# A vision tower on one NeuronCore: second attention and second MoE reordered, three small jobs moved from POOL

## The chip, the cores and the metric

The kernel runs on one core of a Trainium2 chip. The metric is the device time of one execution, in microseconds. Three runs of the kernel before gave 543.36, 541.69 and 552.29 us, with a median of 543.36 us.

## The reference, cut to what matters

Sixteen images are cut into 49 patches each, embedded into 256 features (the stream `h`), and go through two layers. Each layer is an attention and a mixture of experts (MoE). Only layer 1, the second one, is touched by the change.

```python
h = tok(x)                                   # (16 images, 49 rows, 256)
h = h + attn0(layernorm(h)); h = h + moe0(layernorm(h))     # layer 0, 32 experts, top 8
x = layernorm(h)                             # layer 1, attention
Q, K, V = x @ wq + bq, x @ wk + bk, x @ wv + bv
Q, K, V = (y.reshape(B * H, S, D) for y in (Q, K, V))       # 16 heads of 16, by a plain reshape
ctx = softmax(Q K^T / 4) V                   # then reshaped back to (B, S, 256)
out = ctx @ wo + bo + x
h = h + (out - mean) * rsqrt(var + eps) * gamma + beta
x = layernorm(h)                             # layer 1, MoE
scores = sigmoid(x @ router_weight.T)        # 8 experts, the better of 2 groups, top 2
comb = weights of the chosen two, normalised
h = h + sum_e comb[e] * (silu(x @ w_gate[e]) * (x @ w_up[e])) @ w_down[e]
      + (silu(x @ sw_gate) * (x @ sw_up)) @ sw_down         # the shared expert, no weight
```

The reshape of Q, K and V does not follow the heads: it takes 16 values at a stretch from the flat memory of an image. [...]

## The kernel before, in words

The 16 images are 8 tiles of two images (`TILES` = 8), with two images side by side on 128 partitions. Every engine runs its own program, written out by hand, and the engines meet on semaphores. Nothing is scheduled automatically: the order of the lines in each engine's section is the order of execution.

The second attention is a software pipeline over the tiles. A pass `t` of the loop works on several tiles at once:

- tile `t`: `combine(t)` adds the eight gathered expert rows of layer 0 to the stream (DVE, L935). Then `new_rows` normalises it into `N` (L956), `turn_rows1` transposes it (PE, L1681), `project_queries` and `project_keys_and_values` multiply it by the weights (PE, L1480, `wqkv`), and `add_qkv_bias` adds the bias (DVE, L964). SyncE (SP in the profile) writes the result out in `store_qkv` (L557).
- tile `t-1`: SP reads Q and K back in their new shape (L571, four transfers) and V (L580, four). PE transposes them (`turn_queries_and_keys`, L1700). DVE builds the masked key pairs (`key_pairs`, L971), PE scores (`score_pairs`), and DVE subtracts the maximum (L981, L986).
- tile `t-2`: ScalarE (ACT) takes exponentials (L1279). PE transposes them (`turn_probs1`, L1722), ACT copies them (L1283), PE multiplies by V (`attend`), and DVE divides by the sums (`scale_heads`, L993 and L994). SP writes the context out (`move_results`, L586), waits until it has landed, and reads it back as rows (`load_results`, L594).
- tile `t-3`: PE transposes those rows (`turn_results`, L1739) and multiplies them by `wo` (`project_results`). DVE adds the residual (`add_residual`, L1000), which holds `N + bo1`, then normalises, scales and adds to the stream (L1007, L1013), and normalises again (`final_rows`, L1020).
- tile `t-4`: PE transposes (`turn_final_rows`, L1751) and routes; ACT copies; POOL (GpSimd) takes the low halves (`split_rows`, L1424).

POOL gathers the expert rows of a tile with eight indirect transfers (L1394). In the same loop it makes `N + bo1` (L1416), adds `beta` to the stream (L1417) and does `split_rows`.

In the second MoE every matrix is split into a high and a low part, and each product is three products. The token axis has two halves `h`, and the routed experts follow the shared one, so there are nine experts and 18 pairs of `gate_up` (PE, L1480, 12 products of 392 columns) and `down` (PE, L1801, 12 products of 256 columns). The sums of `down` gather in four PSUM banks that ACT has cleared before (L1330). Between the two, ACT takes silu and the high half, and DVE the weight, the product and the low half (L1135, L1113, L1115). The weights of the experts come from DVE's routing chain (L1063 to L1103), are transposed by PE (L1811), written out and spread over all partitions by SP (L615, L622). At the end DVE adds the four banks to the stream (L1141) and SP stores the output (L636).

Of the kernel before, what the change touches and what calls it, by code (L numbers as in the profile page):

```python
# [115 lines left out]
def vit_tower(nc, dram, out):  # L116
    ctx = ExitStack()
    with ctx:
# [128 lines left out]
        residual = [sb(f"residual{n}", [P, D]) for n in range(3)]  # L247
# [153 lines left out]
        residual_ready = sem("residual_ready")  # L401
# [6 lines left out]
        sums_cleared = sem("sums_cleared")  # L408
# [43 lines left out]
        def _(sp):  # L452
# [166 lines left out]
            def spread_weights(n):  # L619

                at = bass.ds(n * (2 * TOKENS), 2 * TOKENS)
# [3 lines left out]
            spread_weights(0)  # L625
            with sp.Fori(0, (E1 - 4) // 2) as i:
                sp.wait_ge(comb_loaded, i * 16 + 16)
                spread_weights(i + 1)
# [3 lines left out]
            spread_weights(E1 // 2 - 1)  # L632
# [5 lines left out]
            sp.wait_ge(out_stored, 32)  # L638
# [6 lines left out]
        def _(ve):  # L645
# [274 lines left out]
            def combine(t):  # L920
# [4 lines left out]
                if t > 0:  # L925
                    ve.wait_ge(gathered[t % 3], 16 * TOP0 * (t // 3 + (1 if t % 3 else 0)))
                for k in reversed(range(TOP0)):
# [11 lines left out]
                steps.wait()  # L939
                steps.do(nc.vector.tensor_tensor(stream, stream, other, ALU.add))  # L940
                ve.sem_inc(combined, 1)
# [9 lines left out]
            def new_rows(t):  # L951
                ve.wait_ge(root_n, t + 1)
                if t >= 2:
                    ve.wait_ge(residual_ready, t - 1)
                steps.do(nc.vector.reciprocal(rstd_n[:], dev_n[:]))
                nc.vector.tensor_scalar(N[t % 2][:], H[:, t, :], moments_n[:, 0:1], rstd_n[:], ALU.subtract, ALU.mult  # L956
# [40 lines left out]
            def add_residual(t):  # L997
                ve.wait_ge(projected1, t + 1)
                ve.wait_ge(residual_ready, t + 1)
                ins = nc.vector.tensor_tensor(Z[t % 2][:], psum[:, 3, D:2 * D], residual[t % 3][:], ALU.add)  # L1000
                steps.do(ins)
                ve.sem_inc(z_ready, 1)
# [20 lines left out]
            for t in range(TILES + 3):  # L1023
                if among(t):
                    combine(t)
                if among(t - 3):
                    add_residual(t - 3)
                if among(t):
                    row_stats(H[:, t, :], stats_n)
# [853 lines left out]
```

## Time and profile before

| what | value |
|---|---|
| median of three runs | 543.36 us |
| the profiled execution's own time | 546.58 us |
| its span, first to last instruction | 544.8 us |
| mean granted TensorE clock | 0.851 |
| PE busy | 404.5 us, 74% |
| DVE busy | 363.7 us, 67% |
| ACT, POOL busy | 250.0 us, 242.6 us |
| second attention, first bias add to last | 301.26 to 417.73 us |
| last bias add to the first product of the second MoE | 417.73 to 458.88 us |
| second MoE, to the last `down` | 458.88 to 534.73 us |
| last adds and output | 534.76 to 544.8 us |

The busy shares are averages over stages with different limits. The chain that ended last is 49% PE, 23% DVE and 13% DMA over the whole program. In the second attention it runs through transfers, PE and DVE in turn; in the second MoE it is almost all PE. A row of a timeline gives the start in us from the beginning of the span, the length in us, and the instruction; an `x12` at the end says that twelve in a row were merged.

### The profile page before, as it was taken

How to read it: one execution, taken by the hardware profiler on the slowest of the kernel's cores; microseconds unless marked ns; L12 is line 12 of the kernel's file. 1: busy time of each engine (PE TensorE's matmuls, PEld its weight loads, DVE VectorE, ACT ScalarE, POOL GpSimd, SP SyncE). 2: the span in 40 equal slices, each digit the busy share in tenths (PEclk: the TensorE clock that was granted, in tenths of full speed). 3: DMA queues.
4: the chain of work that ended last, by engine and by line, in shares of the span. 5: the costliest groups of instructions: out<-in, count | busy, mean ns of one | idle time of the engine just before them, and what ended most of it. 6: DMA issues, size and time to landing. Idle time of an engine off the chain costs nothing.

```text
span 544.8 us, 9913 instructions
## 1 busy us (share of the span) xinstructions
PE 404.5 (74%) x3253; PEld 357.4 (66%) x3253; DVE 363.7 (67%) x849; ACT 250.0 (46%) x491; POOL 242.6 (45%) x243
## 2 busy tenths in 40 slices
PE   5899989885368999999963266574678435889991
PEld 4778877664168999999952145454456325779991
DVE  5767767764569999999982464679875334454542
ACT  1245555544327888888840043344555425122230
POOL 0103665665554445445477788856101221234410
PEclk9999989985559999999995677788887566899998
DMA  8996111111166999999854747664443420143101
GB/s 284 406 412 228 65 57 50 54 60 53 59 205 190 311 326 319 314 319 317 293 191 134 132 108 131 111 116 83 66 67 59 45 61 13 63 141 118 63 0 59
DMA packets 102238, 82.85 MB, mean 152 GB/s; under 512 B 69406, under 2 KB 74942, under 8 KB 102078
## 3 DMA queue, kind: packets, MB, share of 16 engines
q1 hardware_dynamic: 96062, 69.58, 43.5%
q0 software_dynamic: 6144, 12.87, 7.9%
q8 instruction: 17, 0.28, 0.2%
q14 instruction: 15, 0.12, 0.1%
HBM read 56.40 MB, written 29.94 MB: 158 GB/s over the span
## 4 chain that ended last, share of the span: by engine, by line
PE 49%; DVE 23%; DMA 13%; issue 6%; SPq 3%; ACT 3%; DVEq 0%; POOL 0%; POOLq 0%; ACTq 0%
PE psum L1480 36%; DMA work<-qkv_flat 4%; PE psum L1801 4%; DMA qkv_flat<-work 3%; SPq L571 2%; DVE y_rows L868 2%; PE psum L1622 2%; PE psum L1700 2%; PE psum L1528 1%; DMA gate_w<-in_gate_w 1%; DVE work L964 1%; DVE N_low L873 1%; PE psum L1491 1%; DVE work L860 1%; DVE H L935 1%
## 5 line engine op out<-in xcount | busy, mean ns | idle before, releaser
L1368 POOL DMA_INDIRECT expert_rows<-row,slots x64 | 63.2, 987 | 51.1 <-issue 26.6
L1480 PE MATMUL psum<-N_high,w_high 128*128 128x256 f32 (+1 forms) x264 | 83.3, 315 | 3.3 <-DVE N_low L873 2.2
L1375 POOL TENSOR_TENSOR w_low<-gu_w,w_high 128x768 fp32r<-128x768 f32 x30 | 55.7, 1856 | 60.6 <-ACT w_high L1194 60.6
L1480 PE MATMUL psum<-N_low,w_high 128*128 128x256 f32 (+1 forms) x264 | 80.6, 305 | 0.0
L1480 PE MATMUL psum<-N_high,w_low 128*128 128x256 f32 (+1 forms) x264 | 80.2, 304 | 0.0
L1394 POOL DMA_INDIRECT spare<-expert_results,used_slots x48 | 49.2, 1024 | 19.0 <-issue 12.5
L1480 PEld LDWEIGHTS psum<-N_high,w_high 128*128 128x128 f32 x264 | 51.7, 196 | 3.8 <-issue 3.6
L1480 PEld LDWEIGHTS psum<-N_high,w_low 128*128 128x128 f32 x264 | 51.6, 195 | 0.0
L1480 PEld LDWEIGHTS psum<-N_low,w_high 128*128 128x128 f32 x264 | 51.5, 195 | 0.0
L1152 ACT ACT_TABLE_LOAD x35 | 44.9, 1283 | 9.4 <-DMA tok_b<-in_tok_b 8.7
L1480 PE MATMUL psum<-wqkv,NT 128*128 128x256 f32 x96 | 37.5, 551 | 0.5 <-ACT NT L1271 0.5
L1480 PE MATMUL psum<-dn_high,hid_high 128*128 128x256 f32 x128 | 35.2, 286 | 1.8 <-DVE dn_low L886 1.8
L1480 PE MATMUL psum<-dn_low,hid_high 128*128 128x256 f32 x128 | 34.8, 282 | 0.0
L1681 PE MATMUL psum<-const,N 128*128 128x128 f32 x16 | 4.7, 390 | 37.2 <-DVE N L956 37.2
L1480 PEld LDWEIGHTS psum<-NT,spare 128*128 128x128 f32 x256 | 29.7, 192 | 1.4 <-ACT NT L1163 0.8
L1480 PEld LDWEIGHTS psum<-wqkv,NT 128*128 128x128 f32 x96 | 25.9, 288 | 6.9 <-issue 1.4
L1480 PE MATMUL psum<-NT,spare 128*128 128x98 f32 x256 | 29.9, 273 | 0.6 <-DMA gate_w<-in_gate_w 0.6
L1194 ACT CAST w_high<-gu_w 128x768 fp32r<-128x768 f32 x32 | 26.6, 834 | 5.6 <-DMA gu_w<-in_gu_w 5.0
L1681 PEld LDWEIGHTS psum<-const,N 128*128 128x128 f32 x16 | 2.0, 178 | 38.6 <-DVE N L956 26.5
L1433 POOL CAST w_high<-gu_w 128x512 fp32r<-128x512 f32 (+1 forms) x18 | 9.5, 528 | 39.8 <-PE psum L1801 26.6
L1622 PE MATMUL psum<-const,xrows 128*128 128x128 f32 x128 | 20.6, 286 | 8.9 <-DMA xrows<-expert_rows 8.9
L1238 ACT CAST hid_high<-work 128x512 fp32r<-128x512 f32 x32 | 19.9, 622 | 15.2 <-DVE work L860 15.0
(223 smaller groups left out, 1090.4 us busy)
## 6 DMA issues: line engine op xcount, KB each, us to landing
gu_w<-in_gu_w SPq DMA_DIRECT2D x32, 384.0 KB, 4.2
expert_rows<-zeros SPq DMA_DIRECT2D x2, 4096.0 KB, 23.0
dn_w<-in_dn_w SPq DMA_DIRECT2D x32, 256.0 KB, 3.5
xrows<-expert_rows SPq DMA_DIRECT2D x32, 256.0 KB, 3.8
expert_results<-y_rows SPq DMA_DIRECT2D x32, 256.0 KB, 3.6
gu_w<-in_w SPq DMA_DIRECT2D x9, 384.0 KB, 3.7
room<-comb_flat SPq DMA_DIRECT2D x4, 784.0 KB, 4.5
qkv_flat<-work SPq DMA_DIRECT2D x8, 384.0 KB, 2.6
```

Of the source, the lines that this page charges most:

```text
L571: sp.dma_start(QK_rows[t % 2][SLOT * im:SLOT * im + SLOT, n, :].rearrange("q (h d) -> q h d", d=HD), head_rows(t, im, n)).then_inc(qk_load ...
L868: nc.vector.tensor_copy(y_rows[u][:].rearrange("p c f -> p (c f)"), bank(u, 3)).then_inc(y_ready, 1)
L1152: nc.scalar.activation(table_of[:, n:n + 1], cols("eps"), function)
L1194: nc.scalar.copy(gu_high[u][:], gu_w[u][:].rearrange("p k n -> p (k n)")).then_inc(gu_high_ready, 1)
L1238: nc.scalar.copy(hid_high[u], hid[u]).then_inc(hid_high_ready, 1)
L1368: pool.indirect_dma_start(table, bass.IndirectOffsetOnAxis(ap=slots[:, t, k:k + 1], axis=0), row[t % 2][:], None, bounds_check=E0 * ROWS - ...
L1375: nc.gpsimd.tensor_tensor(gu_low[u][:], gu_w[u][:].rearrange("p k n -> p (k n)"), gu_high[u][:].bitcast(F32), ALU.subtract).then_inc(gu_lo ...
L1394: pool.indirect_dma_start(gathered_rows[t % 3][:, k, :], None, results[0:rows, :], bass.IndirectOffsetOnAxis(ap=used_slots[:, t, k:k + 1], ...
L1480: mm = nc.tensor.matmul(dst, a, b, start=(n == 0), stop=(n == len(terms) - 1))
L1622: mm = nc.tensor.transpose(bank(u, 0)[:, f * CAP + c * P:f * CAP + (c + 1) * P], xrows[u][:, c, f * P:(f + 1) * P], cols("ident"))
L1700: mm = nc.tensor.transpose(psum[:, 2 + n, g * P:(g + 1) * P], QK_rows[t % 2][:, n, g * P:(g + 1) * P], cols("ident"))
L1801: mm = nc.tensor.matmul(psum[:, 4 + at // 2, (at % 2) * D:(at % 2 + 1) * D], a, b, start=False, stop=True, skip_group_check=True)
```

## The change

The attention loop gets another order on each engine. On PE, `turn_rows1` comes first, `project_keys_and_values` comes before `score_pairs`, and `turn_results` and `project_results` are at the end of pass `t` for tile `t-2`, where they were in the middle of the next pass. On DVE, `combine` works one tile ahead (`t+1`), the normalisation of tile `t` starts the pass right behind `add_residual`, and the passes over the scores come after the bias add. ACT and SP follow; SP's order differs only for the last two tiles, where the context goes out ahead of the values' loads.

POOL keeps only the gathers, the zeroing of `hid1` and the splitting of weights. `beta` is added by DVE, `split_rows` is done by DVE, and `bo1` is added by PE as a third product inside `project_results`, so that `N` itself (three buffers now) is the residual.

In the second MoE the shared expert moves from the first place to the second. The first is now routed expert 0, whose hidden rows are not weighted: DVE adds its `down` result to the stream with the weight as a scalar (`add_first_expert`). `down` of the first two experts starts its banks with the first product, so ACT clears nothing. DVE works the first experts' products in between the steps of its routing chain. The output leaves in three pieces instead of one.

```diff
@@ SP, second attention
                 if among(t - 1):
                     load_queries_and_keys(t - 1)
+                    if among(t + 1):
+                        load_values(t - 1)
+                if among(t - 2):
+                    move_results(t - 2)
+                if among(t - 1) and not among(t + 1):
                     load_values(t - 1)
                 if among(t - 2):
-                    move_results(t - 2)
                     load_results(t - 2)
@@ SP, the output
-            sp.wait_ge(final_ready, TILES // 2)
-            for im in range(2):
-                sp.dma_start(out.rearrange("(t i) q f -> i q t f", i=2)[im],
-                             H[SLOT * im:SLOT * im + S, :, :]).then_inc(out_stored, 16)
+            for pairs, lo, hi in ((2, 0, 4), (3, 4, 6), (4, 6, 8)):
+                sp.wait_ge(final_ready, pairs)
+                for im in range(2):
+                    sp.dma_start(out.rearrange("(t i) q f -> i q t f", i=2)[im, :, lo:hi, :],
+                                 H[SLOT * im:SLOT * im + S, lo:hi, :]).then_inc(out_stored, 16)
@@ DVE, residual without POOL
-                ve.wait_ge(residual_ready, t + 1)
-                ins = nc.vector.tensor_tensor(Z[t % 2][:], psum[:, 3, D:2 * D], residual[t % 3][:], ALU.add)
+                nc.vector.tensor_tensor(Z[t % 2][:], psum[:, 3, D:2 * D], N1[t % 3][:], ALU.add).then_inc(z_ready, 1)
@@ DVE, first expert
+            def add_first_expert(h):
+
+                ve.wait_ge(down1_done, h + 1)
+                for t in range(HT * h, HT * (h + 1)):
+                    ins = nc.vector.scalar_tensor_tensor(H[:, t, :], psum[:, 4 + t // 2, (t % 2) * D:(t % 2 + 1) * D],
+                                                         comb1[:, 0, t:t + 1], H[:, t, :], ALU.mult, ALU.add)
+                ins.then_inc(first_added, 1)
@@ ACT, no clearing
-            for b in range(4, 8):
-                ins = nc.scalar.copy(psum[:, b, :], zeros[:, 0:psum.shape[2]])
-            ins.then_inc(sums_cleared, 1)
@@ POOL
-                if among(t + 3):
-                    gather(t + 3)
-                if among(t):
-                    residual_rows(t)
-                if among(t - 4):
-                    split_rows(t - 4)
+            for t in range(-1, TILES + 4):
+                if among(t + 4) and t + 4 > 2:
+                    gather(t + 4)
@@ PE, project_results
-                product(psum[:, 3, D:2 * D], [(CXT1[t % 2][:, g, :], wo1[:, g, :]) for g in range(KD)]).then_inc(projected1, 1)
+                product(psum[:, 3, D:2 * D], [(CXT1[t % 2][:, g, :], wo1[:, g, :]) for g in range(KD)]
+                        + [(ones, bo1[0:1, :])]).then_inc(projected1, 1)
@@ PE, start of the second MoE
             gate_up(0, 0)
             gate_up(0, 1)
             pe.wait_ge(hid1_ready, 1)
+            down(0, 0, alone=True)
+            pe.wait_ge(down1_split, 2)
+            gate_up(1, 0)
+            pe.wait_ge(hid1_ready, 2)
             pe.wait_ge(comb_ready, 1)
-            nc.tensor.transpose(psum[0:E1 * TILES, 0, 0:P], comb1[:].rearrange("p e t -> p (e t)"), cols("ident")
+            nc.tensor.transpose(psum[0:E1 * TILES, 2, 0:P], comb1[:].rearrange("p e t -> p (e t)"), cols("ident")
                                 ).then_inc(comb_turned, 1)
-            pe.wait_ge(sums_cleared, 1)
-            down(0, 0)
+            down(0, 1, alone=True)
             pe.wait_ge(comb_copied, 1)
```

The first place is one pass of PE's loop in the middle of the second attention. First the kernel before; `PR` are the probabilities, `y_rows` the context read back, `row` the final rows, `work` the Q and K read back, and the score products read `room` and `QK`.

```order
L1722 MATMUL psum<-const,PR 128x128 x8
L1739 MATMUL psum<-const,y_rows 128x128 x2
L1751 MATMUL psum<-const,row 128x128 x2
L1480 MATMUL psum<-wo,CXT 128x256 x2
L1480 MATMUL psum<-router_w,CXT 128x8 x2
L1480 MATMUL psum<-VB,PRT 64x34 x16
L1681 MATMUL psum<-const,N 128x128 x2
L1700 MATMUL psum<-const,work 128x128 x4
L1480 MATMUL psum<-wqkv,NT 128x256 x2
L1480 MATMUL psum<-room,QK 64x98 x16
L1480 MATMUL psum<-wqkv,NT 128x256 x4
```

The same pass of PE in the changed kernel.

```order
L1702 MATMUL psum<-const,N 128x128 x2
L1743 MATMUL psum<-const,PR 128x128 x8
L1774 MATMUL psum<-const,row 128x128 x2
L1501 MATMUL psum<-wqkv,NT 128x256 x2
L1501 MATMUL psum<-router_w,CXT 128x8 x2
L1501 MATMUL psum<-VB,PRT 64x34 x16
L1721 MATMUL psum<-const,work 128x128 x4
L1501 MATMUL psum<-wqkv,NT 128x256 x4
L1501 MATMUL psum<-room,QK 64x98 x16
L1760 MATMUL psum<-const,y_rows 128x128 x2
L1501 MATMUL psum<-wo,CXT 128x256 x2
L1501 MATMUL psum<-bo,const 128x256
```

The keys' and values' product moved ahead of the scores; the work on `y_rows` moved to the end of the pass, with one product more, and the normalised rows' transposes to its start.

The second place is DVE at the turn from one pass to the next in the changed kernel: the bias add of tile `t`, the score passes of `t-1`, and then the start of the next pass.

```order
L966 TENSOR_TENSOR work<-psum,bqkv 128x768
L1016 RECIPROCAL rstd_h<-dev_h 128x1
L1019 TENSOR_SCALAR row<-H,moments_h,rstd_h 128x256
L983 TENSOR_REDUCE top<-psum 128x16
L988 TENSOR_TENSOR room<-psum,top 128x784
L1001 TENSOR_TENSOR Z<-psum,N 128x256
L957 RECIPROCAL rstd_n<-dev_n 128x1
L958 TENSOR_SCALAR N<-H,moments_n,rstd_n 128x256
L949 BN_STATS stats_z<-Z 128x6
```

Before, the bias add ended the pass, and `combine` came between it and the residual's add; now the add into `Z` is what the next tile's normalisation stands behind.

The third place is DVE at the start of the second MoE in the changed kernel, from the sorting of the router's scores on; `silu<-silu,psum` is the hidden product and `hid_low` the low half.

```order
L1132 MAX sorted<-choice 128x8 x8
L1107 TENSOR_TENSOR silu<-silu,psum 128x392
L1137 MAX_INDEX index<-sorted,choice 128x8 x8
L1113 TENSOR_TENSOR hid_low<-silu,hid_high 128x8x49
L1140 CAST index1f<-index 128x16
L1144 TENSOR_TENSOR picks<-const,index1f 128x128
L1146 TENSOR_TENSOR picked<-picks,sig 128x128
L1148 TENSOR_REDUCE weight<-picked 128x16
L1107 TENSOR_TENSOR silu<-silu,psum 128x392
```

Before, both hidden products stood behind the whole routing chain; now the first one and its low half lie inside it.

## Rows read from the trace of the kernel before

**Rows 1.** Chain of waits, second attention: start us, length us, what.
```profile
288.42 3.22 DMA spare<-expert_results,used_slots
...
302.24 3.00 DMA qkv_flat<-work
...
312.02 1.12 PE psum L1700 x4
...
337.37 2.73 DMA qkv_flat<-work
...
346.42 1.12 PE psum L1700 x4
...
417.73 0.97 DVE work L964
```

**Rows 2.** SP's timeline, contexts out and back, early and last tile.
```profile
346.21 1.60 SPq L586 DMA_DIRECT2D ctx_flat<-CX  x2
351.17 0.62 SPq L594 DMA_DIRECT2D y_rows<-ctx_flat  x2
...
441.81 0.99 SPq L586 DMA_DIRECT2D ctx_flat<-CX  x2
445.66 0.62 SPq L594 DMA_DIRECT2D y_rows<-ctx_flat  x2
```

**Rows 3.** Chain of waits, second MoE.
```profile
457.80 0.17 ACT logits L1302
...
468.66 0.44 PE psum L1811
...
481.63 2.15 PE psum L1480 x12
483.78 1.40 PE psum L1801 x12
...
533.04 1.69 PE psum L1801 x12
```

**Rows 4.** DVE's timeline: `combine` from first to last, and the stream's add twice.
```profile
402.19 0.34 DVE L932 TENSOR_SCALAR spare<-spare,weights 128x256 f32<-128x256 f32 x1
...
405.35 0.42 DVE L940 TENSOR_TENSOR H<-H,spare 128x256 f32<-128x256 f32 x1
...
439.87 1.29 DVE L1013 SCALAR_TENSOR_TENSOR H<-Z,rstd_z,H 128x256 f32<-128x256 f32 x1
...
453.17 0.48 DVE L1013 SCALAR_TENSOR_TENSOR H<-Z,rstd_z,H 128x256 f32<-128x256 f32 x1
```

**Rows 5.** PE's timeline in a pass at the full clock.
```profile
402.26 1.09 PE L1722 MATMUL psum<-const,PR 128*128 128x128 f32 x8 [0.98 <-ACT PR L1279]
...
405.77 1.13 PE L1480 MATMUL psum<-VB,PRT 128*64 128x34 f32 x32
```

**Rows 6.** PE's timeline behind the last bias add, at half clock.
```profile
432.73 1.97 PE L1722 MATMUL psum<-const,PR 128*128 128x128 f32 x8 [3.43 <-ACT PR L1279]
...
437.88 1.13 PE L1480 MATMUL psum<-VB,PRT 128*64 128x34 f32 x32
447.86 0.69 PE L1739 MATMUL psum<-const,y_rows 128*128 128x128 f32 x2 [8.85 <-DMA y_rows<-ctx_flat]
...
449.01 2.07 PE L1480 MATMUL psum<-wo,CXT 128*128 128x256 f32 x4
```

**Rows 7.** Busy time by stretch; PEclk is the granted clock, 1.00 is full.
```profile
393.00:399.80 6.80, 5.36 (x45) 3.71 (x46) 3.45 (x8) 2.53 (x5) 2.24 (x4) 0.50 0.52 45
399.80:410.20 10.40, 6.25 (x61) 4.68 (x59) 9.66 (x26) 5.34 (x12) 1.35 (x2) 0.99 0.44 76
```

**Rows 8.** POOL's timeline, a gather and a split of weights.
```profile
295.15 1.00 POOL L1394 DMA_INDIRECT spare<-expert_results,used_slots  x1 [0.30 <-issue]
...
439.56 1.32 POOL L1435 TENSOR_TENSOR w_low<-gu_w,w_high 128x512 fp32r<-128x512 f32 x1
```

**Rows 9.** Stretch of the output transfer; last columns are clock, DMA share, GB/s.
```profile
538.00:543.60 5.60, 0.00 (x0) 0.00 (x0) 0.00 (x0) 0.00 (x0) 0.00 (x0) 0.66 0.44 140
```

More of the change, by code:

```diff
@@ L246, in vit_tower @@
         CXT1 = two("CXT1", [P, KD, P])
-        residual = [sb(f"residual{n}", [P, D]) for n in range(3)]
+        N1 = N + [sb("N2", [P, D])]
         stats_n, stats_z, stats_h = (sb(f"stats_{x}", [P, 6]) for x in "nzh")
@@ L924, in combine @@
                 other = rows[TOP0 - 1]
-                if t > 0:
+                if t > 0 and TOP0 - 1 in ranks:
                     ve.wait_ge(gathered[t % 3], 16 * TOP0 * (t // 3 + (1 if t % 3 else 0)))
-                for k in reversed(range(TOP0)):
+                for k in ranks:
                     if t == 0:
@@ L938, in combine @@
                         steps.wait_but_newest()
-                steps.wait()
-                steps.do(nc.vector.tensor_tensor(stream, stream, other, ALU.add))
-                ve.sem_inc(combined, 1)
+                if 0 in ranks:
+                    steps.wait()
+                    nc.vector.tensor_tensor(stream, stream, other, ALU.add).then_inc(combined, 1)
             def row_stats(src, stats):
@@ L1028, in _ @@
                 if among(t):
-                    row_stats(H[:, t, :], stats_n)
+                    new_rows(t)
                 if among(t - 3):
+                    ve.wait_ge(z_ready, t - 2)
                     row_stats(Z[(t - 3) % 2][:], stats_z)
                 if among(t):
+                    steps.mark(nc.vector.tensor_tensor(H[:, t, :], H[:, t, :], beta[:], ALU.add))
+                if among(t + 1):
+                    combine(t + 1, (7, 6))
+                if among(t - 3):
+                    if not among(t + 1):
+                        steps.wait()
+                    moments_of(stats_z, moments_z, var_z)
+                if among(t + 1):
+                    combine(t + 1, (5, 4, 3, 2, 1, 0))
+                if among(t - 2):
+                    scale_heads(t - 2)
+                if among(t - 4):
+                    split_rows(t - 4)
+                if among(t - 3):
+                    scale_residual(t - 3)
+                    finish_stream(t - 3)
+                if among(t + 1):
+                    ve.wait_ge(combined, t + 2)
+                    row_stats(H[:, t + 1, :], stats_n)
+                if among(t - 3):
+                    (steps.wait_but_newest if among(t + 1) else steps.wait)()
+                    row_stats(H[:, t - 3, :], stats_h)
+                if among(t + 1):
                     (steps.wait_but_newest if among(t - 3) else steps.wait)()
@@ new lines, in _ @@
+            hidden_low(1, 1)
+            steps.wait()
+            ve.sem_inc(comb_ready, 1)
+            ve.wait_ge(comb_turned, 1)
+            nc.vector.tensor_copy(comb_T[:], psum[0:E1 * TILES, 2, 0:P]).then_inc(comb_copied, 1)
+            for h in range(2):
+                add_first_expert(h)
+                ve.wait_ge(silu1_ready, h + 3)
+                hidden_product(h + 2, h)
+                hidden_low(h + 2, h)
+            ve.wait_ge(comb_loaded, 16)
+            for h in range(2):
+                weighted_hidden(h + 4, h, comb_b[:, TOKENS + h * HALF:TOKENS + (h + 1) * HALF])
@@ L1799, in down @@
                     x_high, x_low = (x[:, t, :, :].rearrange("p i q -> p (i q)") for x in (hid1_high[h], hid1_low[h]))
[L1800 removed]
+                    for n, (a, b) in enumerate(three(x_high, x_low, w_high, w_low)):
                         mm = nc.tensor.matmul(psum[:, 4 + at // 2, (at % 2) * D:(at % 2 + 1) * D], a, b,
[L1802 removed]
+                                              start=alone and n == 0 and at % 2 == 0, stop=True, skip_group_check=True)
                 mm.then_inc(down1_done, 1)
```

217 lines of the change are left out of this document (104 added, 113 removed).

## The prediction, made before the changed kernel ran

> **What bounds the kernel now.** I read the chain of waits first. In the second attention it goes round once a tile, the same way each time: SP stores Q, K, V, the store lands, Q and K come back, PE transposes them. From a store to these transposes it is 9.8 us for tile 0 and 9.05 us for tile 2; then PE works off the rest of its pass, the scores ahead of the keys' and values' product, and DVE's bias add closes the circle [rows 1]. The store of tile 2 starts at 337.37, and the bias add of tile 7 at 417.73, so its store at 418.72: five tiles in 81.35 us, **16.3 us each**. SP's timeline shows a second round trip, of the contexts: from the first issue out to the first issue back 4.96 us while gathers are in flight, 3.85 us when it is alone [rows 2]; from the issue back to PE's transposes 2.2 us [rows 2, 4]. In this order it lies beside the first circle and costs nothing except behind the last tile. The second MoE is PE's alone: `gate_up` of one half 2.15 us, `down` 1.40 us, one behind the other [rows 3].
>
> **The attention loop, part by part.** The circle through Q and K gets shorter: the product of keys and values no longer stands behind the scores, and the score passes of DVE no longer ahead of the bias add. It would close in 9.05 + 1.1 (transposes) + 1.9 to 3.5 (the product) + 1.0 (add) = 13 to 14.7 us. But another circle closes now. DVE starts a pass with `add_residual(t-3)`, and behind it on the same engine stands the normalisation of tile `t`; behind that, PE's `turn_rows1(t)`; behind that on PE, the transposes of the probabilities of `t-2`, its `attend`, its `scale_heads`, the contexts' round trip, and `project_results(t-2)`, which the next `add_residual` waits for. I call the start of `add_residual(t)` A(t) and lay out the circle from A(0) on:
> - A to the start of the transposes of the probabilities: 1.0 us for add and normalisation (an estimate: three DVE steps of at most 0.42 [rows 4]), and 0.2 to 0.4 for two transposes: 1.2 to 1.4.
> - from there to the end of `attend`: 4.6 us in a pass at the full clock (402.26 to 406.90 [rows 5]), 6.3 at the half clock (432.73 to 439.01 [rows 6]). The results' copy and transposes go out of this stretch, the query product comes into it; I take 4.3 and 5.6.
> - `scale_heads` 0.7, handing over 0.03, the contexts out and back to PE 3.85 + 2.2 = 6.05.
> - transposes and product: 447.86 to 451.08 is 3.2 at half clock [rows 6]; the new product for `bo1` adds one of the five, 0.5: 3.7. At the full clock about 2.3.
>
> That is **14.5 us with PE at the full clock throughout, 17.5 at the half clock throughout**. DVE is not far behind: `combine` is 3.6 us from 402.19 to 405.77 [rows 4], and with what stands ahead of it DVE reaches `scale_heads` 5.3 us after A, where PE at the full clock needs 5.5.
> Which clock? The rows show both, in turn: 1.2 GHz from 393.0 to 399.8, with PE idle for much of what came before, and 2.4 GHz from 399.8 to 410.2 [rows 7]. In the new pass PE stands idle before the scores (key pairs come late on DVE) and again until the contexts are back, some 3 of 5 us, right ahead of `turn_results`. So I take the probabilities' stretch at half clock (1.5 us more than 14.5) and half of the price of the results' stretch (0.7 of 1.4): **16.7 us a tile**.
>
> **Start and end of the loop.** DVE now combines tile 1 before it adds the bias of tile 0. The last gather of tile 1 issues at 295.15 and a gather takes 3.2 us to arrive [rows 1, 8]: 298.4, combine 3.6, statistics 0.8, so the bias add runs to 303.8 and the store of tile 0 is 1.6 later than 302.24. The next two tiles close on the Q and K circle in 15 us: stores at 318.8 and 333.8, against 337.37 for the third. The contexts of tile 0 go out behind the loads at about 328.8 and are back on PE 4.96 + 2.2 later, so A(0) = 338.5. Four rounds of 16.7 give A(4) = 405.3. The store of tile 7 comes behind the read-back of tile 5: 1.4 + 5.6 + 0.7 + 3.9 + 0.7 = 12.3 later, at 417.6, **1.1 earlier** than 418.72.
> Behind it, the kernel before needs 39.25 us to the last copy of router scores at 457.97 [rows 1, 3]. The new order gains nothing there: PE's transposes of tile 7's probabilities now stand behind the results of tile 6. I get A(5) 4.9 us behind the store, contexts of tile 6 out at 10.5, back on PE at 16.5 and A(6) at 19.8, contexts of tile 7 out at 25.3 (before: 441.81 - 418.72 = 23.1 [rows 2]), A(7) at 35.1, and 6.85 more as before: 41.9, **2.6 later**.
>
> **Work taken from POOL.** `N + bo1`, `beta` and the low halves leave POOL, whose gathers then follow each other closely. DVE takes `beta` and two small low halves per tile, 0.4 us each (an estimate from the add of 256 columns [rows 4]), counted in the 5.3 above or hidden behind the contexts' round trip; if DVE became the bound, they would cost 0.8 a tile. In exchange POOL runs through the zeroing and the first two weights' splits right behind the last gather, about 9 us in one piece, in the middle of the loop. While POOL's subtraction of 1.32 us ran, DVE's add of two on-chip operands took 1.29 us instead of 0.48 [rows 4, 8]. Three or four such hits are 2.5 to 3.2 us, in a pass in which DVE has 2 to 3 us to spare: I count 0, and 3 us is the bound. By the Trainium skill, page "SBUF — State Buffer", section "Terms", DVE and GpSimd hold a shared port pair exclusively and the loser blocks for the whole instruction. The row agrees in size. By that rule every two-operand instruction of DVE may wait out whatever POOL has started, and the sum would be 3 us higher.
>
> **The second MoE.** From the last copy L: `gate_up` starts 0.5 behind it (DVE's low half in place of POOL's 0.9), and the first two take 7.2 us as before at a clock still rising. Then PE waited: the hidden row stood behind the whole routing chain, `down` began at 468.7, and the weights' trip through memory came on top [rows 3]. In the new order silu (ACT has nothing to clear) and product are ready inside the routing chain, so the first `down` follows at L + 7.7. I then lay out: down 1.4, gate_up 2.15, transpose 0.3, down 1.4, gate_up 2.15, a wait of 0.5 for DVE's four scaled adds, down, gate_up, down, gate_up: L + 22.7. By then the weights, out at L + 12, have landed. Twelve `gate_up` and fourteen `down` are left, 45.4, and the wait ahead of the last `down` stays: the last gate_up ends at 481.63 + 13 x 3.55 + 2.15 = 529.9, `down` starts at 533.04, 3.1 us [rows 3]. Sum L + 71.2, against 534.73 - 457.97 = 76.8: **5.6 us earlier**. Bounds: nothing if DVE lags everywhere, 7.5 if also the 0.5 and the clock's rise go.
> **The output.** It moves 0.8 MB at 140 GB/s in 5.6 us and begins over 3 us behind the last `down` [rows 9]. Half of it can now start about 2.9 us earlier, beside the last `down`, and the rate holds: **2.9 us**; bounds 0 and 4.5.
>
> **Sum.** -1.1 + 2.6 - 5.6 - 2.9 = -7.0. The profiled execution itself took 546.58 (span 544.8 and 1.8 around it), so 539.6; it is 3.2 above the median of 543.36, which gives **536.4 us** for the median.
>
> **Rivals.**
> 1. *PE stays at the full clock.* For it: PE has about 10 us of work in 14.5. Against: the rows show both levels at as much work [rows 7]. Rounds of 15, A(4) at 398.5, store of tile 7 at 409.4 (9.3 earlier), the tail 2 shorter: -19.8, **523.6 us**. Chance 0.22.
> 2. *Half clock all the way.* Rounds of 17.5: store of tile 7 at 420.8 (+2.1), tail +3.3, the rest as above: -3.1, **540.3**. Chance 0.20.
> 3. *Slower than before: the contexts' round trip, now on the circle.* If it keeps its early 4.96 us beside other transfers instead of 3.85 [rows 2], at half clock a round is 18.6, the store of tile 7 comes 7.6 late, the tail 5.5, against -8.5: +4.6, **548 us**. It decides from 18.3 us a round on. Against it: gathers end by about 364. Chance 0.05.
> 4. *The change doesn't do what it says in the second MoE:* DVE, not PE, sets the first experts' pace, and the idle time only moves; 2.5 of 5.6 stay: **539.5**. Chance 0.08.
> 5. *POOL's splits hold DVE for the full 3 us*, as above: **539.4**. Chance 0.05.
>
> The forecast keeps 0.40. A measurement of this kernel can tell about 2% from no change, 10.9 us, so faster means below 532.5. Rival 1 and a fifth of what lies between it and the forecast do that: 0.32. Slower by 2% is 554.2, 0.02; within 0.66. The range reaches over most of rival 1's side and rival 2: 525.5 to 542.
>
> **What would show it.** Starts of the residual's adds 16.7 us apart with PE idle ahead of the results' transposes: the circle is right. Adds 13 to 15 apart, or the DVE waiting mostly for PE's Q and K transposes: wrong. The clock row during the results' product tells rival 1 from 2. In the MoE, no idle PE between the second `gate_up` and the first `down`. It would be wrong altogether if a wait I do not see, on SP or ACT, sets the rounds.

## The result, and the profile after

The changed kernel takes **558.17 us** (median of four runs, 555.32 to 559.90). The kernel before took 545.25 us beside it (median of four, the three shown and one of 547.14). The ratio is **1.0236**, with a 95% interval of 1.0186 to 1.0286: slower by 2.4%, though the interval does not settle whether by more than 2%. The run of 552.29 us of the kernel before was a slow execution, and the ratios here compare fast ones only. I had forecast 536.4 with a range of 525.5 to 542. The direction was wrong, not only the size.

The profiled execution of the changed kernel took 559.63 us, its span is 557.8 and its mean granted clock 0.826, against 546.58, 544.8 and 0.851 before. First the chain of waits through one round of the second attention: start us, length us, what.

```profile
399.27 0.42 DVE Z L1001
...
399.80 0.42 DVE N L958
...
400.26 0.69 PE psum L1702 x2
400.95 1.71 PE psum L1743 x8
...
403.09 3.25 PE psum L1501 x40
...
406.66 0.43 DVE CX L996
...
407.11 0.28 SPq L585
...
407.44 3.63 DMA ctx_flat<-CX
...
411.09 0.27 SPq L593
...
413.33 0.70 PE psum L1760 x2
...
414.48 3.24 PE psum L1501 x6
...
417.74 0.42 DVE Z L1001
```

This is the circle that the prediction described, link by link: residual's add, normalisation, two transposes, the probabilities' transposes, `attend`, scaling of the heads, the contexts out and back, transposes and product, next add. Nothing of the trip of Q and K is in it. But it takes 18.47 us, not 16.7. The group of that add on the profile's page says what DVE did meanwhile (columns: count, busy us and mean ns, then idle us ahead of it and what ended them):

```profile
L1001 DVE TENSOR_TENSOR Z<-psum,N 128x256 f32<-128x256 f32 x8 | 3.4, 424 | 40.4 <-PE psum L1501 40.4
```

DVE stands idle for 5 us on average ahead of each of the eight adds (2.96 to 7.26), and PE's last product ends each of these waits. It also waits for `attend` ahead of scaling the heads, 1.94 us in this round and 1.02 to 4.84 in all the others but the second, so `beta`, which DVE took over from POOL, does not set these rounds. The low halves come behind that scaling, beside the contexts' trip. PE's timeline shows the results' stretch (start, length, instruction, idle time before it and what ended it):

```profile
413.33 0.69 PE L1760 MATMUL psum<-const,y_rows 128*128 128x128 f32 x2 [2.78 <-DMA y_rows<-ctx_flat]
414.48 2.08 PE L1501 MATMUL psum<-wo,CXT 128*128 128x256 f32 x4 [0.46 <-ACT CXT L1327]
416.48 1.22 PE L1501 MATMUL psum<-bo,const 1*128 1x256 f32 x2
```

Before the contexts land, PE is idle for 2.78 us. Then the product with `wo` takes 2.08 us, as in [rows 6] at the half clock, and not 1.1. Behind it stands the new product for `bo1`: one row deep, and 1.22 us long. The stretches show the clock (from and to, length, busy us of PE, of its weight loads, DVE, ACT and POOL, then granted clock, DMA share, GB/s):

```profile
399.30:417.70 18.40, 12.88 (x104) 9.80 (x104) 11.61 (x32) 7.37 (x16) 0.00 (x0) 0.69 0.45 60
413.30:417.70 4.40, 3.91 (x8) 1.97 (x8) 0.00 (x0) 1.14 (x2) 0.00 (x0) 0.50 0.57 86
396.08:399.27 3.19, 2.69 (x8) 1.34 (x8) 0.00 (x1) 1.14 (x2) 0.00 (x0) 0.82 0.41 86
435.80:454.00 18.20, 11.27 (x91) 8.21 (x92) 6.64 (x18) 6.87 (x14) 0.00 (x0) 0.50 0.25 26
```

The results' stretch of this round runs at 1.2 GHz, and behind the last store whole rounds do. Six of the eight results' stretches have a granted clock of 0.50. The sixth has 0.58. The fourth, the row of 396.08, has 0.82: it takes 3.2 us in place of 4.4, but its round had run `attend` at the half clock (1.93 us, here 1.13), so the round is 18.3 us all the same.

The balance of the two spans, in us, from the issue of the last store of Q, K, V (S7), the last copy of router scores (L), the end of the last `down` and the end of the span:

| stretch | before | after | change | forecast |
|---|---|---|---|---|
| start to S7 | 418.72 | 430.08 | +11.4 | -1.1 |
| S7 to L | 39.1 | 49.0 | +9.9 | +2.6 |
| L to the end of the last `down` | 76.9 | 71.2 | -5.8 | -5.6 |
| behind it | 10.1 | 7.6 | -2.5 | -2.9 |
| sum | 544.8 | 557.8 | +13.0 | -7.0 |

Everything behind L came as forecast. All of the error lies in the loop and its tail: 20 us. One round stands out besides, from 361.00 to 381.01. There POOL zeroes and splits in one piece while DVE combines. The timelines of POOL and then of DVE:

```profile
363.19 1.37 POOL L1488 CAST hid_high<-zeros 128x512 fp32r<-128x512 f32 x2
...
372.27 0.78 POOL L1460 TENSOR_TENSOR w_low<-gu_w,w_high 128x256 fp32r<-128x256 f32 x1
```

```profile
366.26 0.82 DVE L939 SCALAR_TENSOR_TENSOR H<-room,weights,H 128x256 f32<-128x256 f32 x1
367.01 1.49 DVE L939 SCALAR_TENSOR_TENSOR room<-room,weights 128x256 f32<-128x256 f32 x1
```

Most steps of `combine` that take 0.48 us elsewhere take 0.82 to 1.49 here, and its run from 362.6 to 369.9 is 7.3 us where it is 3.6 otherwise. Half of that was slack: the heads were scaled 9.1 us behind the residual's add, where it is 7.4 in the round shown first.

### The profile page after: what moved, and what is told of

It is laid out like the page before. It is cut to its first block, busy times and chain, and to the rows that moved or that the text cites. A ratio compares the mean times of both kernels' runs of the same rounds, so it can differ in the third digit from the quotient of the medians.

```text
span 557.8 us, 9886 instructions
## 1 busy us (share of the span) xinstructions
PE 423.4 (76%) x3269; PEld 370.2 (66%) x3269; DVE 368.6 (66%) x878; ACT 247.9 (44%) x488; POOL 228.0 (41%) x211
## 4 chain that ended last, share of the span: by engine, by line
PE 51%; DVE 21%; DMA 13%; issue 6%; ACT 3%; SPq 3%; POOL 0%; DVEq 0%; POOLq 0%; ACTq 0%
PE psum L1501 38%; DMA ctx_flat<-CX 5%; PE psum L1823 4%; DMA y_rows<-ctx_flat 3%; PE psum L1743 2%; DVE y_rows L872 2%; DVE N_low L877 2%; PE psum L1643 1%; PE psum L1549 1%; SPq L579 1%; DVE work L864 1%; PE psum L1512 1%; DVE work L863 1%; DMA qkv_flat<-work 1%; PE psum L1760 1%
## 5 line engine op out<-in xcount | busy, mean ns | idle before, releaser
L1458 POOL CAST w_high<-gu_w 128x512 fp32r<-128x512 f32 (+1 forms) x18 | 10.1, 564 | 140.5 <-PE psum L1501 117.8
L1438 POOL DMA_INDIRECT spare<-expert_results,used_slots x48 | 51.3, 1069 | 15.9 <-issue 13.1
L1501 PE MATMUL psum<-wqkv,NT 128*128 128x256 f32 x96 | 35.5, 529 | 0.9 <-ACT NT L1311 0.9
L1501 PE MATMUL psum<-wo,CXT 128*128 128x256 f32 x68 | 28.6, 561 | 4.2 <-ACT CXT L1327 3.7
L1001 DVE TENSOR_TENSOR Z<-psum,N 128x256 f32<-128x256 f32 x8 | 3.4, 424 | 40.4 <-PE psum L1501 40.4
L1278 ACT CAST hid_high<-work 128x512 fp32r<-128x512 f32 x32 | 19.9, 621 | 15.7 <-DVE work L864 15.6
L1643 PE MATMUL psum<-const,xrows 128*128 128x128 f32 x128 | 20.2, 282 | 8.5 <-DMA xrows<-expert_rows 8.5
```

Source lines behind the costliest of these rows:

```text
L1278: nc.scalar.copy(hid_high[u], hid[u]).then_inc(hid_high_ready, 1)
L1438: pool.indirect_dma_start(gathered_rows[t % 3][:, k, :], None, results[0:rows, :], bass.IndirectOffsetOnAxis(ap=used_slots[:, t, k:k + 1], ...
L1501: mm = nc.tensor.matmul(dst, a, b, start=(n == 0), stop=(n == len(terms) - 1))
L1643: mm = nc.tensor.transpose(bank(u, 0)[:, f * CAP + c * P:f * CAP + (c + 1) * P], xrows[u][:, c, f * P:(f + 1) * P], cols("ident"))
```

## The experiments

All ratios are to the kernel before, run on the same chip beside each variant. The changed kernel's own is 1.0236. A difference in us to the changed kernel is one of medians that were not taken beside each other. The kernel before had medians of 545.25 to 547.4 us beside the variants, so such a difference is good to about 2 us. A round is the time from one residual's add to the next.

**1. The old loop with the new MoE and output.** The kernel before, with the change's edits behind the loop alone: the first expert's order, `down` of the first two experts starting its banks with its first product, the output in three parts.

> The second attention in the order of the kernel before, with its residual, beta and low halves on POOL; the second MoE and the output in the new order. Theory A (the loss is all in the attention loop and its tail, and the gain behind it stands by itself): last copy of router scores at about 458 as before, 71.2 us from there to the end of the last down (POOL's low half in place of DVE's costs 0.2 to 0.4 of it), output 7.6: 8 us faster than before, about 537. Rival B (the new order of the MoE is only quick because the new loop had split the first two experts' weights early and left DVE the low halves): the first gate_up or the first downs wait, and less than 4 of the 8 us remain, 541 or more.

Measured: 535.74 us, ratio 0.9816 (0.9759 to 0.9874). L at 455.65, the last `down` ends 70.95 later, 7.5 to the end of the span at 534.1. Theory A holds: the gain behind the loop stands by itself and needs nothing of the new loop. The whole loss is in the attention and its tail.

**2. `bo1` off PE.** DVE adds it to the normalised rows while it waits for `attend`.

```diff
-                        + [(ones, bo1[0:1, :])]).then_inc(projected1, 1)
+                        ).then_inc(projected1, 1)
 # DVE, ahead of scale_heads(t - 2)
+                    ve.wait_ge(rows_turned, t + 1)
+                    steps.mark(nc.vector.tensor_tensor(N1[t % 3][:], N1[t % 3][:], bo1[:], ALU.add))
```

> The changed kernel, with bo1 added to the normalised rows by DVE, off the circle, right ahead of scaling the heads, in place of the one-row product on PE. Theory A (the one-row product stands on the circle with 1.1 to 1.2 us at the half clock): rounds 1.1 shorter, eight of them and the tail's, 9 us faster than the changed kernel, about 549. Rival B (the product is hidden, or DVE's extra 0.4 us takes its place): less than 3 us, 555 or more. My forecast had priced it at 0.5, which would give 4 us, 554.

Measured: 547.10 us, ratio 1.0006 (0.9967 to 1.0044), 11 us less than the changed kernel. The rounds from the third residual's add on are 17.2, 17.2, 17.3, 15.5 and 16.1 us, against 18.3, 18.5, 18.0, 18.1 and 17.4. In the first three the granted clock is 0.70, where the changed kernel has 0.69, 0.68 and 0.78. The product's 1.1 to 1.2 us are gone and nothing took their place. Theory A holds.

**3. PE kept busy ahead of the results.** Five products of 256 columns that nothing reads, where PE waited for the contexts.

```diff
                 if among(t - 2):
+                    product(psum[:, 2, D:2 * D], [(cols("ident"), wqkv1[:, 0, 0:D]) for g in range(5)])
                     turn_results(t - 2)
```

> The changed kernel, with five idle products of 256 columns on PE between the scores and the results' transposes, where PE waits for the contexts; nothing reads them. In the changed kernel they fill 2.4 of 2.8 us of idle time at the half clock, 1.2 at the full one. Theory A (PE runs the results' stretch and the one behind it at the half clock because it stood idle ahead of them): with the gap filled the granted clock is higher in at least part of the round, the products of wo take 1.0 in place of 2.1 us, a round is 1 to 2.5 us shorter, 8 to 20 us in all, 538 to 550. Rival B (the clock stays down whatever fills the gap): same rounds, or up to 0.5 us longer where the filler runs over the landing, 558 to 562.

Measured: 544.95 us, ratio 0.9950 (0.9919 to 0.9981), 13 us less than the changed kernel **with more work on PE**. PE's timeline of the same stretch, then the clock of a round:

```profile
402.98 2.43 PE L1501 MATMUL psum<-wqkv,const 128*128 128x256 f32 x10
405.81 0.44 PE L1760 MATMUL psum<-const,y_rows 128*128 128x128 f32 x2 [0.41 <-DMA y_rows<-ctx_flat]
406.71 1.13 PE L1501 MATMUL psum<-wo,CXT 128*128 128x256 f32 x4 [0.46 <-ACT CXT L1327]
407.77 0.69 PE L1501 MATMUL psum<-bo,const 1*128 1x256 f32 x2
```

```profile
393.50:408.50 15.00, 11.52 (x114) 8.74 (x114) 11.61 (x32) 7.37 (x16) 0.00 (x0) 1.00 0.47 67
```

The idle time ahead of the transposes is 0.41 us in place of 2.78, and the granted clock 1.00 through the round. The product with `wo` takes 1.13 us, the one-row product 0.69. The transposes of the probabilities, 1.91 us in the changed kernel, take 1.04. The round shown is 15.0 us; the others from the third add on are 16.2, 16.6, 14.9 and 15.2 at 0.89, 0.90, 0.77 and 0.84. Over all rounds the granted clock rose from 0.65 to 0.85. The five products are ten instructions and took 2.43 us at the full clock, twice what I had expected.

Theory A holds as to the gain: more work on PE ahead of the results brought the clock up and the rounds down. Its reason, idle time right ahead of the stretch, is not shown alone. In the changed kernel only 0.77 us of idle time stood ahead of the transposes at 376.60, and that stretch ran at 0.50; 2.80 us stood ahead of those at 396.08, and that one began at the full clock.

By the Trainium skill, page "TensorE: Matmul & The Clock Gate", section "HAM oscillation — how this bites in real kernels", there is a kernel whose PE waits for a transfer in every tile and starts every tile at the lower clock. The traces agree in part: in the four rounds up to 417.74 the changed kernel's transposes of the probabilities take 1.91 to 1.92 us, at the half clock, but within the round the clock rises again (0.69 over the round shown).

**4. Both at once.**

> The changed kernel with both single cures at once: the five idle products ahead of the results' transposes, and bo1 added by DVE. Apart, they gave 13 and 11 us against the changed kernel's 558.2. Theory A (clock and one-row product are separate terms of the same circle; at the full clock the one-row product costs 0.7 in place of 1.2): 558.2 - 13 - 7 = 538, rounds of 14.5 to 15 where PE is at the full clock, which is what my circle gave for it without the one-row product's 0.3 to 0.5. Rival B (each cure works by keeping PE's clock up and they are the same gain): 543 to 546.

Measured: 535.66 us, ratio 0.9817 (0.9753 to 0.9882), 22.5 us less than the changed kernel. The stretches of two of its rounds:

```profile
389.00:403.40 14.40, 10.90 (x112) 8.44 (x112) 11.89 (x33) 7.38 (x16) 0.00 (x0) 1.00 0.49 70
403.40:417.90 14.50, 10.95 (x114) 8.79 (x115) 8.31 (x23) 7.13 (x15) 0.00 (x0) 1.00 0.51 70
```

Rounds of 14.4, 14.4, 14.5 and 14.7 us. These are the rounds from the third add on; the first two are 16.6 and 20.2 us (experiment 10). Theory A holds, and the gain is 2 us more than I added up. From S7 (414.31) to L it is 39.7 us, where the changed kernel needs 49.0: the tail had lost by the same two causes.

**5. The results one pass later.** A fourth buffer for the normalised rows lets DVE normalise before it adds the residual. PE and ACT handle the results of tile `t-3` behind the probabilities' transposes of `t-2`, as the kernel before did.

```diff
 # PE
                     turn_probs1(t - 2)
+                if among(t - 3):
+                    turn_results(t - 3)
 ...
                     project_queries(t)
+                if among(t - 3):
+                    project_results(t - 3)
 ...
-                if among(t - 2):
-                    turn_results(t - 2)
-                    project_results(t - 2)
 # DVE: new_rows(t), beta, combine(t + 1, (7, 6)), and only then
+                    add_residual(t - 3)
```

> The changed kernel, except that the results of a tile are transposed and projected one pass later, behind the transposes of the next tile's probabilities, on PE and ACT, with the residual's add behind the normalisation on DVE and a fourth buffer for the normalised rows. Theory A (the circle through the contexts' round trip sets the round): with it cut, the next bound is the circle through Q and K, or PE's own work at half clock, 15 to 16 us a tile in place of 18.5; store of tile 7 near 412, about 530 to 535 in all, 25 us faster than the changed kernel and faster than the kernel before. Rival B (the half clock and DVE's work set the round, wherever the results stand): rounds stay at 17.5 to 18.5, within 5 us of the changed kernel. Rival C (the round trips collide on SP's queue instead): rounds of 16.5 to 17, near 543.

Measured: 551.41 us, ratio 1.0065 (1.0029 to 1.0102). Only 7 us of the 25 expected; rounds of 17.6, 17.3, 15.8 and 16.9 behind one of 23.1, in which POOL's casts and splits lay (362.2 to 371.5). Theory A was too simple. The contexts' trip is off the circle, but the chain of waits shows what took its place:

```profile
402.62 0.44 DVE Z L1001
...
406.08 0.04 DVE H L945
...
409.37 0.48 DVE room L973
...
412.20 0.97 DVE room L988
...
413.28 0.42 DVE N3r L958
...
413.75 0.69 PE psum L1702 x2
...
416.99 3.05 PE psum L1501 x11
```

The add of the residual waits for PE, and on DVE the last six rows of `combine`, the key pairs, the score passes and the next normalisation stand behind it; PE's products stand behind that normalisation. DVE is idle for 4.7 to 7.6 us ahead of each such add and late with everything after it.

**6. `combine` ahead of the residual's add.** Experiment 5 with the steps of `combine` moved from behind that add to ahead of it, where DVE was idle.

> The kernel with the results deferred by one pass, with one edit more: DVE combines the next tile wholly ahead of the residual's add, where it stood idle for 5.5 us waiting for PE, in place of behind it. Theory A (with the contexts' round trip off the circle, the circle that closes is residual's add, combine, key pairs, scores, shift, normalisation, transposes and products, residual's add, 17.3 us): combine's 3.2 us leave it, rounds of 14 to 15, last store 15 us earlier, 530 to 537 in all. Rival B (17.3 us is set by the trip of Q and K or by PE at the half clock, and DVE only fits in): rounds stay above 16.5, 546 or more.

Measured: 537.56 us, ratio 0.9809 (0.9753 to 0.9866): 14 us less than experiment 5, with rounds of 14.7, 15.9, 14.4 and 15.7 behind one of 19.6. Theory A holds, 0.6 us above its range. The changed order can be mended without a filler, by not letting DVE wait with work behind it.

**7. Rearranged by that circle.** The next normalisation goes ahead of the score passes too, `bo1` to DVE, and the rows' and results' transposes and products on PE ahead of the probabilities' transposes.

> The deferred kernel rearranged by that circle: combine ahead of the residual's add, the next tile's normalisation ahead of the score passes on DVE, the rows' and results' transposes and products on PE ahead of the probabilities' transposes, so that they lie beside DVE's score passes, and bo1 added by DVE. If DVE's own circle is what sets 17.3 us, rounds fall to 13 to 14.5, where the trip of Q and K closes (9.05 + 1.1 + 1.9 + 1.0, worked out before), and the whole is 520 to 532, faster than the kernel before and than the old loop with the new MoE. If the trip of the contexts or SP's queue sets it, rounds stay near 16.3 as before, and it is 538 to 545.

Measured: 535.43 us, ratio 0.9779 (0.9737 to 0.9821). Rounds fell to 13.2, 13.1 and 13.5, then 14.9 and 13.9, but the whole gained only 2 us over experiment 6 and lies in neither range that I had given. Its first add comes at 344.24, against 337.74 in experiment 4, and its first two rounds are 16.0 and 18.2.

**8. Probabilities first, then with three products that nothing reads behind the scores.**

> The rearranged deferred kernel, with the transposes of the probabilities and attend ahead of the earlier tile's results on PE and ACT. In its former state the results' transposes waited for the contexts at 401.13, and attend stood behind them: contexts' store 408.12 to 393.97, the same trip on the circle once more, 14.15 us. Theory A (that trip is the bound): attend comes 2 us earlier, rounds of 12.5 to 13.5, 524 to 531. Rival B (DVE, with 11.6 us of work in a round, or the trip of Q and K binds at 13.5 to 14): 532 to 535.

> The same with three idle products behind the scores. If the half clock still stands on its circle: 2 to 6 us faster than without them. If DVE or a trip through memory binds: the same within 1.5 us.

Measured: 533.43 us, ratio 0.9789 (0.9744 to 0.9834), and with the products 532.39 us, ratio 0.9764 (0.9724 to 0.9803). The intervals of these two and of experiment 7 overlap, so the runs don't tell them apart. With the three products the granted clock of the third to the fifth round rose from 0.77, 0.88 and 0.70 to 0.88, 1.00 and 0.84, and the whole stayed within 1.5 us: that the half clock binds here is not shown. The rounds of the first are 14.5, 14.4, 16.1 and 15.1, longer than in experiment 7, so theory A is wrong. The shorter time came from other places: the residual's add of the third tile at 374.31 in place of 378.41, and the last round of 8.1 us. What binds these rounds stays open.

**9. The filler in the old loop.**

> The old attention loop with the new second MoE and output, with five idle products ahead of the transposes of the probabilities. Theory A (the filler helps the changed kernel because PE stands on its circle at the half clock; in the old order the circle goes through the trip of Q and K, and PE is on it for 4 to 5 us only): gain of 0 to 5 us, 531 to 536. Rival B (a filler gains the same 13 us wherever PE runs at the half clock): 523.

Measured: 535.32 us, ratio 0.9809 (0.9759 to 0.9859), against 0.9816 without: no difference. The stretches of the whole loop, first without the products and then with them, say why this is a weak test:

```profile
339.83:448.97 109.14, 65.25 (x620) 49.01 (x617) 70.53 (x164) 46.34 (x100) 41.15 (x54) 0.78 0.48 78
341.30:448.94 107.64, 78.86 (x700) 62.34 (x701) 70.53 (x163) 46.78 (x100) 40.91 (x54) 0.80 0.50 80
```

The granted clock went from 0.78 to 0.80 only, against 0.65 to 0.85 in the changed loop. Without the products the old loop's transposes of the probabilities (1.09 us) and products with `wo` (1.13) were at the full clock already in the rounds up to 421.40. So a filler does not gain wherever PE has gaps; whether a higher clock would gain in the old order is not shown.

**10. POOL's splits held back**, first in the changed kernel until seven tiles' router scores are copied, then in that of experiment 4 until four are.

```diff
                 if t == TILES - 4:
+                    pool.wait_ge(logits_copied, TILES - 1)
                     for x in hid1_high + hid1_low:
```

> The changed kernel, with POOL's zeroing of the hidden rows and the first weights' splits held until seven tiles' router scores are copied, so that POOL computes nothing while DVE combines tiles. Theory A (POOL's splits held DVE in one round and cost 1.5 to 2.5 us of it): the round of 20.0 us becomes 18.3, 2 us faster than the changed kernel. Rival B (that pass had slack): no difference. Rival C (the splits now run into the head of the second MoE): up to 3 us slower, and the first gate_up starts later than 0.6 behind the last copy of router scores.

> The kernel with the five idle products and bo1 on DVE, and POOL's zeroing and first splits held until four tiles' router scores are copied (407.7 there). Without that wait one round is 20.2 us where its neighbours are 14.4, and in it one add of DVE (into the stream, 0.48 us elsewhere) lasts 3.31 us beside POOL's casts. Theory A (POOL's casts and splits hold DVE, at the full clock without slack): that round falls to 15 to 17, and the splits, now beside passes in which DVE has no tile to combine, cost less than 2 us there: 2 to 4 us faster, 532 to 534. Rival B (they cost the same wherever they lie): no difference, 535 to 537. Rival C (the long round comes from gathers and late loads): the round stays at 19 to 20.

Measured, the first: 558.48 us, ratio 1.0212 (1.0170 to 1.0254), no difference. Its trace shows both sides of it. The long round is gone: 18.0, 18.0, 18.0 in place of 19.0, 20.0, 18.3. Behind the last residual's add it is given back: the casts and splits (469.23 to 478.2) now hold DVE's last steps, one normalisation of 0.41 us takes 1.06, and from that add to L it is 9.4 us instead of 7.9. It is rival C's collision, one stretch earlier than I had put it. The second: 532.06 us, ratio 0.9787 (0.9712 to 0.9862), 3.6 us less than experiment 4, though the two intervals overlap. The round of 20.2 us became 17.1, while the one ahead of it grew from 16.6 to 17.9. In experiment 4 that round held this row of DVE, beside these of POOL:

```profile
362.50 3.31 DVE L1012 SCALAR_TENSOR_TENSOR H<-Z,rstd_z,H 128x256 f32<-128x256 f32 x1
```

```profile
362.70 1.17 POOL L1491 CAST hid_high<-zeros 128x512 fp32r<-128x512 f32 x2
363.81 1.16 POOL L1491 CAST hid_low<-zeros 128x512 fp32r<-128x512 f32 x2
364.92 0.60 POOL L1461 CAST w_high<-gu_w 128x512 fp32r<-128x512 f32 x1
365.61 1.33 POOL L1463 TENSOR_TENSOR w_low<-gu_w,w_high 128x512 fp32r<-128x512 f32 x1
```

An add of 0.48 us lasts 3.31 and ends at 365.8, behind the fifth of POOL's casts in a row (365.5). With the splits held back the same add took 0.48 us. The rule of the Trainium skill that the prediction weighed (page "SBUF — State Buffer", section "Terms") has the loser block for the whole instruction. Here it blocked through several of POOL's instructions in a row, so the row is worse than the rule taken by one instruction. It is one row of one trace.

The round lost more than that hold. PE's timeline goes on:

```profile
367.35 0.96 PE L1504 MATMUL psum<-room,QK 32*64 32x98 f32 x32 [3.88 <-issue]
368.24 4.53 PE L1504 MATMUL psum<-wqkv,const 128*128 128x256 f32 x10
372.61 0.38 PE L1763 MATMUL psum<-const,y_rows 128*128 128x128 f32 x2
```

PE was idle for 3.88 us ahead of the scores. Then the unread products took 4.53 us at the half clock, and the results' transposes stood behind them, although the contexts' read-back had been issued at 365.92, 6.7 us earlier, where 2.2 is usual. A filler costs time wherever its own wait ends late.

## Why the prediction was wrong, point by point

**The circle: right.** Its links are those of the chain, and DVE waits ahead of the residual's add for PE, as I said would show it. The two sizes that I had for it were right too, given their clock, but for the one-row product. In us, the round in four pieces:

| piece | full clock, forecast | experiment 4 | half clock, forecast | changed kernel |
|---|---|---|---|---|
| A to the contexts' issue | 6.2 | 6.16 | 7.7 | 7.84 |
| contexts out, until the issue back | 3.85 | 3.97 | 3.85 | 3.98 |
| until PE's transposes | 2.2 | 2.18 | 2.2 | 2.24 |
| results to A | 2.3 | 2.07 | 3.7 | 4.41 |
| sum | 14.5 | 14.4 | 17.5 | 18.5 |

Experiment 4 is without the one-row product. Of the forecast's 14.5 us that product was about 0.3, an estimate: 0.5 of 3.7 at the half clock, taken of 2.3.

**Which clock: the first step that failed.** I took the results' stretch at half of the half clock's surcharge (0.7 of 1.4) and got 16.7 us a tile. It ran at 0.50 in six of eight stretches, and where it ran faster, `attend` ahead of it ran slower. At 18.47 us the four rounds to A(4) would make 73.9. They made 75.8, where I had 66.8: 9.0 us late. Of these, 3.2 are the clock (17.5 in place of 16.7 a round), 2.6 the one-row product (four times 1.14 less 0.5), and the rest, 3.2, lies mostly in the first two rounds, 2.1 above 18.47 together (below). I had written down that PE would be idle right ahead of `turn_results` and still gave the stretch half of the full clock. Experiments 2 and 4 differ by the filler alone and show what the clock is worth: 17.2 us a round with `bo1` on DVE, 14.4 with the gap filled as well, **2.8 us a round**.

**The one-row product: a term mis-sized.** I priced it at 0.5 us, as one of five instructions of its stretch. It is two instructions, and takes 1.14 to 1.22 us at the half clock and 0.69 at the full one. The four instructions with `wo`, 128 rows deep, take 2.08 and 1.13: a pair costs about the same at one row as at 128. The small depth of the contraction bought nothing. Experiment 2 shows it on the path.

**POOL's splits: counted as 0, measured about 2 in this order.** The round from 361.00 to 381.01 is 1.7 us longer than its successor, and 18.0 with the splits moved away. My bound of 3 us was for this; rival 5 had it with a chance of 0.05. With the filler it is dearer: 20.2 us against 17.1 when held back. But it hangs on where the splits fall. In experiment 2 they ran from 364.4 to 373.8, in the same round, when `combine` was more than half done, and that round is 17.1 us, no longer than its successors. The first round (19.0) carries another 0.5 us over the 18.47, with the contexts' trip at 4.28 us and 3.4 more until PE beside gathers in flight, where I had put 3.85 and 2.2 for all rounds.

**Start and tail.** A(0) came at 341.97, not 338.5: stores 1.2 to 1.9 late (the last product of layer 0 already 0.9), the results' stretch 4.4 us long in place of 2.5. Store of tile 7 follows A(4) by 12.34 us, forecast 12.3. Behind it 49.0 us in place of 41.9, by the same two terms, with the clock at 0.50 from 435.8 to 454.0 and beyond. Experiment 4, with both cured, has 39.7.

**Second MoE and output: right.** 71.2 us from L, as forecast, with the first `down` at L + 7.6 (forecast 7.7); the output gained 2.5 in place of 2.9. Experiment 1 shows both without the loop.

**The rivals.** Rival 2 (half clock throughout) came closest in mechanism but kept the one-row product at 0.5. Rival 3, the one on the slower side, named 18.3 us a round as the point from which the change turns slower. That point was passed, though by the clock and the one-row product and not by a contexts' trip of 4.96 us. So 0.05 for that side was too little: from 17.5 us at the half clock, 0.8 us of anything mis-sized led there.

## What to carry to other kernels

When an edit puts a trip through memory on the circle of a loop, PE may stand idle in every round, and its work on the circle is safer priced at the half clock than between the two: here that was 0.8 us a round. Price the move of a small term by its row at that clock: here a product one row deep cost as much as one 128 rows deep. And look on each engine at what stands behind the instruction that waits: moving ready work ahead of it (experiment 6) gave 14 us, as much as any cure of the wait itself. The old loop with the new MoE, 535.74 us, and the mended new loops, 532.06 to 532.39 us, all beat both kernels. Their ratios overlap (0.9816, 0.9787 and 0.9764), so it is not shown that the new loop, mended, beats the old one.

## What the hardware showed unexpectedly

- Ten matrix instructions per tile that nothing reads, 2.43 us of them, made the kernel 13 us faster: PE's granted clock went from 0.65 to 0.85 over the loop, and to 1.00 in one round. In the old order the same filler moved the clock from 0.78 to 0.80 and gave nothing.
- One two-operand add of DVE was held for 3.31 us by a row of POOL's casts, seven times its usual 0.48, which it took again with the casts moved away.
- A product one row deep took 1.14 to 1.22 us at the half clock, as much as its share of products 128 rows deep, and taking it off PE saved 11 us.
